# Moving the expert weights in eight later transfers, and normalising group 0 first

### What does this kernel compute?

```python
shift = jax.nn.silu(t) @ W_ada.T + b_ada
h = _ln(x, ln1_g, ln1_b) + shift
qkv = (h @ Wqkv.T).reshape(b, n, 3, H, HD)
q = _ln(qkv[:, :, 0].transpose(0, 2, 1, 3), qn_g, qn_b)
k = _ln(qkv[:, :, 1].transpose(0, 2, 1, 3), kn_g, kn_b)
...
attn = jax.nn.softmax(scores, axis=-1)
...
x = x + o @ Wout.T
tok = x.reshape(-1, d)
gate = jax.nn.softmax(tok @ Wgate.T, axis=-1)
vals, idx = jax.lax.top_k(gate.T, k_cap)
...
y = jnp.einsum('ked,ehd->keh', g, fc1s) + b1s
y = jax.nn.gelu(y, approximate=True)
y = jnp.einsum('keh,edh->ked', y, fc2s) + b2s
```

### What does the change do?

Each of the two expert loads becomes four loads of two experts (512 KB). SyncE waits ahead of each for the scores of a group: the semaphore value 2 (group 1) for the first two, then 3, 4 and 5 for two each. The experts' first product waits for all eight. On VectorE the normalisation of group 0 moves ahead of the first operation that waits for `wqk`. On TensorE one dummy product behind the transpose of group 0 becomes seven.

```diff
-            sp.dma_start(fc1[:, :, :], T["fc1"]).then_inc(d_fc, 16)
-            sp.dma_start(fc2[:, :, :, :], T["fc2"]).then_inc(d_fc, 16)
+
+            for j, (dst, src) in enumerate(((fc1, T["fc1"]), (fc2, T["fc2"]))):
+                for h in range(4):
+                    sp.wait_ge(s_done, 2 + (4 * j + h) // 2)
+                    es = slice(2 * h, 2 * h + 2)
+                    sp.dma_start(dst[:, es], src[:, es]).then_inc(d_fc, 16)
...
+            normalize(0)
             centre(0)
-            normalize(0)
             centre_less(0)
...
                 if e == 0:
-                    pe.wait_ge(d_fc, 32)
+                    pe.wait_ge(d_fc, 16 * 8)
...
             transpose_h(0)
-            M(S1[:, 0:2 * P].rearrange("p (r t) -> p r t", t=P), ident, ident.unsqueeze(1).to_broadcast([P, 2, P]), start=True, stop=True)
+            for _ in range(7):
+                M(S1[:, 0:2 * P].rearrange("p (r t) -> p r t", t=P), ident, ident.unsqueeze(1).to_broadcast([P, 2, P]), start=True, stop=True)
```

### Where does the old version spend its time?

How to read it: one execution, slowest core, us unless ns; L and a number is a source line. 1 busy time by engine, 2 the same in 40 slices (tenths; PEclk the granted TensorE clock), 3 DMA queues, 4 the chain that set the end, 5 groups by cost and what they waited for, 6 DMA issues and landing times.

```text
span 158.1 us, 4877 instructions; the slowest of 8 cores (153.0 to 158.1 us)
## 1 busy us (share of the span) xinstructions
PE 136.4 (86%) x1944; PEld 96.0 (61%) x1944; DVE 117.4 (74%) x265; ACT 111.1 (70%) x248; POOL 32.8 (21%) x59
## 2 busy tenths in 40 slices
PE   7458999999299999986989979799699999999982
PEld 5222757765173755734738638587699957666752
DVE  0377989969608799899998999899996734333494
ACT  3104697987157889949979887599899667877270
POOL 1207943020006206008713020125000011110000
PEclk9956999999858999999999999999999999999999
DMA  6699989999920000000000000000000000000000
GB/s 102 154 372 317 346 268 347 229 273 332 311 99 0 4 0 4 0 0 4 10 0 4 0 4 0 4 4 0 4 0 4 4 0 4 0 0 0 0 4 17
DMA packets 3054, 12.75 MB, mean 81 GB/s; under 512 B 596, under 2 KB 1112, under 8 KB 2520
## 3 DMA queue, kind: packets, MB, share of 16 engines
q1 hardware_dynamic: 3032, 12.45, 26.1%
HBM read 12.38 MB, written 0.07 MB: 79 GB/s over the span
## 4 chain that ended last, share of the span: by engine, by line
PE 46%; DVE 22%; issue 14%; ACT 10%; DMA 5%; SPq 1%; POOL 0%; DVEq 0%; ACTq 0%
PE PS_ALL L1022 10%; PE PS_ALL L1015 6%; PE PS_ALL L1035 5%; DMA wqk<-in_wqk 5%; PE PS_ALL L1235 4%; DVE ss L680 4%; DVE qkn L688 3%; DVE cmp L761 3%; ACT sq L455 3%; DVE smx L717 3%; PE PS_ALL L1219 2%; ACT kT L483 2%; DVE mx L710 2%; PE PS_ALL L1368 2%; PE PS_ALL L1343 1%
## 5 line engine op out<-in xcount | busy, mean ns | idle before, releaser
L1022 PE MATMUL PS_ALL<-wqk,hT 128*128 128x512 f32 x64 | 35.6, 660 | 0.6 <-DVE wqk L674 0.5
L680 DVE TENSOR_REDUCE ss<-sq 128x8 f32<-128x512 f32 x32 | 21.3, 680 | 7.1 <-ACT sq L455 7.0
L1035 PE MATMUL PS_ALL<-early,qkn 128*128 128x128 f32 x128 | 20.0, 290 | 4.5 <-issue 3.1
L688 DVE TENSOR_TENSOR qkn<-PS_ALL,rstd 128x512 f32<-128x512 f32 x32 | 22.0, 686 | 2.4 <-ACT rstd L467 2.0
L1035 PEld LDWEIGHTS PS_ALL<-early,qkn 128*128 128x128 f32 x128 | 15.7, 150 | 12.0 <-issue 8.4
L455 ACT ACTIVATE sq<-PS_ALL 128x512 f32<-128x512 f32 x32 | 18.2, 592 | 3.7 <-PE PS_ALL L1022 3.5
L483 ACT ACTIVATE kT<-PS_ALL,early 64x512 f32<-64x512 f32 x24 | 18.3, 767 | 1.0 <-PE PS_ALL L1035 0.9
L353 POOL TENSOR_TENSOR smx<-smx,rden 128x512 f32<-128x512 f32 x6 | 6.3, 1047 | 48.3 <-DVE rden L724 48.3
L475 ACT ACTIVATE qT<-PS_ALL,early 128x512 f32<-128x512 f32 x16 | 11.8, 774 | 4.9 <-PE PS_ALL L1035 4.7
L1022 PEld LDWEIGHTS PS_ALL<-wqk,hT 128*128 128x128 f32 x64 | 11.0, 207 | 6.7 <-issue 3.1
L1015 PE MATMUL PS_ALL<-fc,early 128*128 128x256 f32 (+3 forms) x40 | 13.5, 440 | 0.0
(11 more groups left out here) (212 smaller groups left out, 254.9 us busy)
## 6 DMA issues: line engine op xcount, KB each, us to landing
fc<-in_fc SPq DMA_DIRECT2D x2, 2048.0 KB, 31.3
mid_sb<-in_mid SPq DMA_DIRECT2D x1, 1666.0 KB, 16.9
rows_sb<-in_rows SPq DMA_DIRECT2D x1, 1286.0 KB, 23.1
wqk<-in_wqk SPq DMA_DIRECT2D x4, 256.0 KB, 7.5
mid_sb<-in_mid SPq DMA_DIRECT2D x1, 512.0 KB, 8.5
wout_nat<-in_wout_nat SPq DMA_DIRECT2D x1, 512.0 KB, 8.3
wv_nat<-in_wv_nat SPq DMA_DIRECT2D x1, 512.0 KB, 9.9
wv<-in_wv SPq DMA_DIRECT2D x1, 512.0 KB, 10.5
```

The source lines that it names most:

```text
L680: V.tensor_reduce(ss[:, 8 * c:8 * (c + 1)], sq[:, c % 2, :].rearrange("p (h d) -> p h d", d=HD), AX.X, ALU.add).then_inc(ss_done, 1)
L688: V.tensor_tensor(heads(qkn[:, cs]), heads(qk_bank(c)), over(rstd[:, 8 * c:8 * (c + 1)], 8, HD), ALU.mult).then_inc(qkn_done, 1)
L1022: M(qk_bank(c), hT[:, P * g:P * (g + 1)], wqk[:, CH * c:CH * (c + 1)], start=True, stop=True).then_inc(qk_mm, 1)
L1035: last = TR(heads_bank(g, r)[:, P * j:P * (j + 1)], qkn[:, CH * r + P * j:CH * r + P * (j + 1)], ident)
```

### What were the times without the change?

| | us |
|---|---|
| median of 3 runs | 160.57 |
| the profiled execution's own time | 159.91 |
| its span on the slowest core, core 7 | 158.1 |
| spans of the eight cores | 153.0 to 158.1 |
| PE busy, of the span | 136.4 (86%) |
| expert transfer, issue to landing, median | 31.3 |

### Faster or slower?

Run time went down by 3.0%.

The changed kernel takes 155.37 us (median of four, 155.02 to 155.95) against 160.7 us for the kernel before on the same chip: ratio 0.9698, 95% interval 0.962 to 0.9776, faster by 3%. In some executions of every kernel one die runs at a lower clock or the time lies well above the fastest, and ratios and means over the cores are taken without those. The profiled execution took 155.57 us, its longest span being 153.8 us, on core 5.

A forecast was written before the change was run, and what follows sets the result against it. TensorE was taken to set the pace from 16 to 40 us, except for clock losses at two places. 160.57 - 5.1 - 0.7 = 154.8 us, put at 155.2 us for the slowest core and a small remaining stall; range 152.5 to 158.8.

The forecast's parts named there:

- The main cause: At 40 us TensorE's 3.14 us in issue is its instruction fetch held up by the expert transfers.
- The size, 5.1 us: Stall plus clock from 40 us: up to 3.14 plus about 3 us, core 2 showing 5.1 us at the end.
- The start: Group 0's first product: seven dummies cover about 3 of 4 idle us, it sheds 1.2 us, perhaps 0.7 us gets through.
- The way to slower that was named: Pairs of about 1 MB meet PE's fetches in four groups, stalls cool the clock: 164 us; slower overall chance 0.05.

The follow-up runs named there:

- start alone: Kernel before with group 0 normalised ahead of the weights and seven dummies, expert weights still in two transfers right behind the others; 158.49 us, ratio 0.9787.

### Why was the prediction right, and where one step missed?

The forecast was 155.2 us in a range of 152.5 to 158.8; measured were 155.37 us.

**The main cause is the one named.** TensorE ran out of instructions at 40 us. Its next block, one packet of the instruction queue, stood behind the backlog of expert weights: on core 7 it began at 40.7 us, with the weights held back it began at 35.9 us, and with the whole change at 33.5 us. Each time TensorE stood still in this way, it resumed 2.2 to 2.7 us after such a packet began (46 stalls, in the kernel before and five variants). With only the loads moved to eight later transfers the kernel took 156.24 us, ratio 0.97, the same ratio as the whole change. The same eight transfers without their waits took 160.86 us, ratio 0.9999, so it is the lateness and not the split into pieces.

The profiled executions show where the time lies. Means over the eight cores, lowest and highest core behind them, in us:

| kernel | start to the end of the scores of group 1 | from there to the first expert product | the rest |
|---|---|---|---|
| before | 37.5 (36.6 to 38.4) | 62.7 (60.1 to 64.4) | 55.7 |
| loads alone | 38.0 (36.8 to 39.8) | 58.4 (58.3 to 58.8) | 55.8 |
| start alone | 37.5 (36.4 to 39.4) | 60.0 (59.3 to 62.0) | 55.7 |
| whole change | 37.7 (36.3 to 40.0) | 58.4 (58.3 to 58.5) | 55.8 |

The stall and the clock loss behind it lie in the second column. The loads alone take all of it away, 4.3 us in the mean and 6.0 us on the core that was the slowest before.

**The size, 5.1 us, came out near for the slowest core, in part by luck.** It had been read off one core of the kernel before that had a short stall and no clock loss, and ended 5.1 us ahead of the slowest. That core still lost 1.7 us to the stall (60.1 us in the second column against 58.4 us), and had been 0.8 us ahead at the start. What the stall and the clock cost the slowest core was 64.4 - 58.4 = 6.0 us. Against it stands that another core became the slowest, one that ended the scores of group 1 at 39.95 us where the slowest before had ended them at 38.2 us. Both sides cancel to about what was forecast: 158.1 - 6.0 + 1.7 = 153.8 us of span. In the medians the loads alone gave 160.7 x 0.03 = 4.8 us, and averaged over the cores 155.4 - 152.15 = 3.3 us. Stalls differed from core to core (1.5 to 3.1 us), on six of eight the products behind ran on at half rate, and the worst of them set the time.

The scores of group 1 in the chain of waits of core 5 of the changed kernel, and TensorE at the first expert products on core 7 before and on core 5 after:

```profile
38.92 1.03 PE PS_ALL L1049 x64
```

```profile
102.63 0.79 PE L1219 MATMUL PS_ALL<-gT,fc 128*128 128x128 f32 x5 [0.31 <-issue]
```

```profile
98.31 0.91 PE L1223 MATMUL PS_ALL<-gT,fc 128*128 128x128 f32 x6 [0.31 <-issue]
```

**The start was the step that missed.** It was said that the seven dummies take about 0.43 us each, fill the idle time, shorten the first product by 1.2 us and let 0.7 us of that through. On most cores they took 3.19 us together, as thought, and the first product took 1.0 to 1.1 us in place of 2.05. But in the mean nothing of it came through: the four products of group 0 ended at 17.2 us, before at 17.0 us, and 17.5 us with the loads alone. On three cores it did come through: from the moment the input of these products was made to their end they took 5.98 us, where the best core before took 6.62 us, and that is about the 0.7 us foreseen. On core 4 the clock fell behind the dummies instead, and the last two products took 3.34 us in place of 1.98. On core 5 the dummies themselves ran at half rate and took 5.96 us. TensorE of core 4, of core 5 and of core 1 in the changed kernel (one dummy is two records, so the seven are x14):

```profile
14.14 3.34 PE L1026 MATMUL PS_ALL<-wqk,hT 128*128 128x512 f32 x4 [0.75 <-DVE wqk L678]
```

```profile
7.13 0.60 PE L1249 MATMUL PS_ALL<-siluT,early 128*128 128x32 f32 x2 [1.40 <-DVE siluT L774]
7.91 0.47 PE L1014 MATMUL PS_ALL<-early,xn 128*128 128x128 f32 x1 [0.17 <-DVE xn L659]
8.17 5.96 PE L1252 MATMUL PS_ALL<-early 128*128 128x256 f32 x14
13.97 1.88 PE L1026 MATMUL PS_ALL<-wqk,hT 128*128 128x512 f32 x4
```

```profile
6.35 3.19 PE L1252 MATMUL PS_ALL<-early 128*128 128x256 f32 x14
10.71 1.10 PE L1026 MATMUL PS_ALL<-wqk,hT 128*128 128x512 f32 x2 [1.17 <-DVE hT L666]
```

On core 5 the first real product had its input at 11.1 us and had to wait behind the dummies until 13.97 us. On core 7 of the kernel before the input came at 11.1 us as well, the product began at 11.20 us, and the products of group 0 ended 1.75 us earlier than here. On core 1 the dummies were over, and TensorE stood idle, 1.17 us before the product's input was there. But a late start also comes without the dummies: with the loads alone the slowest core, too, was the one whose group 0 ended last, at 19.3 us, as all four products ran at half rate. So the start helps some cores and delays others, and the whole change against the loads alone is 155.37 against 156.24 us, with equal ratios (0.9698 and 0.97) whose intervals all but coincide, and mean spans of 152.0 against 152.15 us. The 0.7 us cannot be shown. The Trainium skill, "TensorE: Matmul & The Clock Gate", section "What's actually happening", says that the slow clock is the default and activity lifts it; core 5 agrees in that its dummies ran at half rate and the products right behind them at full rate. Why the dummies of core 0, which started at 8.04 us after the same wait, ran at full rate from the first is open.

**The way to slower that was named did not come.** It was that the four bursts of about 1 MB meet the later fetches, each with a stall and a clock loss. The bursts came, but left no stall over 0.74 us in the chain of any core. With the 4 MB sent in one piece at 38 us it came in part: seven cores stalled for 1.3 to 3.0 us at 46 to 48 us, one of them lost the clock as well, and the kernel took 158.39 us (ratio 0.9807).

**What the forecast did not see: both halves act on the same stall.** The front half with the loads left as they were gave 158.49 us, ratio 0.9787, and added nothing once the loads were late. Most of that came from its 24 instructions, not its clock. Cutting the opening dummies of the old kernel into more and smaller ones, 24 instructions in the same time, moved the stall by eleven products and cut it to 0.6 to 1.6 us while the clock at the start stayed low; the mean span fell by 1.8 us, against 1.9 us for the front half. The early normalisation and dummies with the old instruction count left a stall of 1.7 us or more on seven cores and gave 0.6% (ratio 0.994). Why a shift of 24 instructions makes the fetch begin 1.2 us earlier is shown in part only. With the backlog gone, the packet began on the earliest core 2.4 us before the end of the scores of group 1 with the old instruction count, and 3.3 us before it with 24 more. If it starts there as soon as it is asked for, it is asked for 0.9 us earlier, while the place where TensorE runs short moved by 0.4 us only. How this becomes 1.2 us in the backlog is open, as the trace does not show when a fetch is asked for.

### What carries over to other kernels?

Where TensorE stands still in "issue" with nothing awaited while the DMA engines are full, look for the packet of the instruction queue: if it starts shortly before the engine resumes (here 2.2 to 2.7 us), hold back the transfers that are not needed soon, and spread them, as one large backlog only moves the stall. A kernel that is measured by its slowest core is limited by losses that hit some cores at random, so read all cores, stretch by stretch. The least disturbed core gives a first estimate of what can be had, but it may carry part of the loss itself (here 1.7 us of it), and the core that is the slowest afterwards can be another one. Dummy products queued ahead of a real one are only free if they are over before its input is there even when they run at half rate.

### What did the runs show of the hardware?

- The instruction packet of 16 KB in question took 0.9 to 1.0 us on every core, beside 32 to 49 packets of data in the kernel before and beside none on seven cores of the changed one; it is its start that moved, by 7 us on core 7. Others in the same traces took up to 2.0 us. In all stalls of this case TensorE resumed 2.2 to 2.7 us after that start.
- Where TensorE runs short depends on how many instructions come before: 24 more in the first 6 us moved a stall at 40 us by eleven products and more than halved it (mean over the cores 2.5 to 1.1 us), and the mean span fell by 1.1%. So an edit far ahead can change the time by this alone.
- The column of the granted clock was no guide at the start. This window of core 5 in the changed kernel says 1.00, while the dummies in it ran at half rate:

```profile
8.00:12.00 4.00, 4.00 (x10) 3.21 (x11) 2.87 (x7) 0.21 (x1) 0.01 (x1) 1.00 0.98 369
```

The ten records in 4 us are 0.4 us each; core 1 needed 3.19 us for 14, about 0.23 us each. In the first microseconds the durations of equal products tell the clock better than that column.
